# A graph, attention and expert layer on one core: the heads of VectorE's four build loops placed at fixed slots of the instruction memory

## The edit

The inner loop of `build` is opened with the call that takes, for each engine, the slot (0 to 255) of a fetch block of instructions at which the loop's first instruction is to lie. Passages 0 to 3 get the slots 0, 56, 128 and 184. The instructions of the body, their order and their waits are the same; the slots between the code ahead and the head are filled up, and a branch leads over them. TensorE's loops and every other loop are as they were.

```diff
@@ build of VectorE
                     off = [dve.snap(start[u] - lo * CK) for u in range(WB)]
-                    with dve.Fori(lo, hi) as p:
+                    with nc.Fori(lo, hi, engines=[mybir.EngineType.DVE], head_slot={mybir.EngineType.DVE: (0, 56, 128, 184)[g]}) as p:
                         for u in range(WB):
```

## The computation

```
xn = layernorm(x)                                   # x: 6250 x 256, float32
x  = x + gnn(xn) + mix(xn)                          # mix: linear attention with 8 heads, and an MLP
x  = x + ffn(layernorm(x))                          # the best 2 of 8 experts for each row

def gnn(h):                                         # three graph convolutions over 200000 edges
    for W, b, activation in layers:
        msg = (h * norm_src[:, None] @ W)[src]
        agg = segment_sum(msg, dst, num_segments=6250)
        h   = agg * norm_dst[:, None] + b           # and relu after the first two
```

## Where the time went without the edit

| | |
|---|---|
| time, median of 3 (lowest to highest) | 4980.21 us (4970.73 to 4987.05) |
| the profiled execution: its time, its span | 4977.19 us, 4975.6 us |
| granted TensorE clock, mean | 0.881 |
| busy share of the span | TensorE 84%, VectorE 51%, ScalarE 22%, GpSimd 11% |
| the build's inner loops, VectorE | from 287 to 1957 us |

### Profiler output for the unedited kernel

One profiled execution on the slowest core, in us unless ns is written; L12 is line 12 of the kernel. 1 busy time (PEld: TensorE's weight loads), 2 busy tenths in 40 slices (PEclk: granted clock), 3 DMA queues, 4 the chain that ended last, 5 costly groups with the idle time before them and its releaser, 6 DMA issues. The chain is left out here.

```text
span 4975.6 us, 91283 instructions
## 1 busy us (share of the span) xinstructions
PE 4174.5 (84%) x27769; PEld 3092.0 (62%) x27770; DVE 2517.9 (51%) x8274; ACT 1099.3 (22%) x2360; POOL 554.3 (11%) x641
## 2 busy tenths in 40 slices
PE   4967877777777776999989999599999805999997
PEld 3923333333333333888868888499999704888886
DVE  7999887887887767111131111255555632111111
ACT  1001122222222334000020000233333301333332
POOL 1000000000000000000000000023223353222221
PEclk7588887888788877999989999799999957999998
DMA  7000011101111112333323333233333332322223
GB/s 201 0 0 25 28 52 52 52 39 52 52 49 56 52 65 91 130 142 129 142 98 137 136 135 139 90 112 113 125 112 116 118 122 59 69 54 53 53 53 79
DMA packets 135404, 420.62 MB, mean 85 GB/s; under 512 B 24373, under 2 KB 82060, under 8 KB 128730
## 3 DMA queue, kind: packets, MB, share of 16 engines
q1 hardware_dynamic: 107658, 367.41, 20.9%
q0 software_dynamic: 26816, 51.08, 4.6%
q10 hardware_dynamic: 784, 0.79, 0.1%
HBM read 292.13 MB, written 133.51 MB: 86 GB/s over the span
## 5 line engine op out<-in xcount | busy, mean ns | idle before, releaser
L752 PE MATMUL bank<-xbuf,abuf 128*128 128x256 f16 (+1 forms) x7203 | 1619.8, 274 | 19.6 <-DMA abuf<-adj 11.0
L754 PE MATMUL bank<-xbuf,abuf 128*128 128x256 f16 x7203 | 1614.9, 273 | 0.1
L712 PE MATMUL bank<-xbuf 128*128 128x392 f16 x3264 | 993.0, 401 | 192.0 <-DVE xbuf L1178 185.5
L1178 DVE TENSOR_SCALAR xbuf<-xbuf 128x392 f16<-128x392 f16 x3264 | 1109.8, 387 | 3.3 <-issue 1.0
L712 PEld LDWEIGHTS bank<-xbuf 128*128 128x128 f16 x3264 | 327.2, 104 | 810.0 <-DVE xbuf L1178 733.6
L752 PEld LDWEIGHTS bank<-xbuf,abuf 128*128 128x128 f16 x7203 | 700.2, 97 | 143.9 <-ACT xbuf L954 19.8
L754 PEld LDWEIGHTS bank<-xbuf,abuf 128*128 128x128 f16 x7203 | 699.4, 97 | 104.0 <-issue 1.0
L1175 DVE TENSOR_TENSOR xbuf<-xbuf 128x256 f16<-128x256 f16 x1632 | 483.1, 296 | 292.8 <-issue 214.6
L919 ACT ACTIVATE abuf<-bank 128x392 f16<-128x392 f32 x784 | 326.4, 502 | 1145.8 <-PE bank L716 1145.8
L825 PE MATMUL bank<-abuf,xbuf 128*128 x1696 | 429.4, 381 | 11.4 <-issue 10.0
L832 PE MATMUL bank<-xbuf,abuf 128*128 128x256 f32 x1696 | 433.7, 383 | 0.0
(11 more groups left out here) (266 smaller groups left out, 3445.2 us busy)
## 6 DMA issues: line engine op xcount, KB each, us to landing
abuf<-adj SPq DMA_DIRECT2D x147, 800.0 KB, 5.9
abuf<-adj SPq DMA_DIRECT2D x147, 768.0 KB, 4.5
adj<-abuf SPq DMA_DIRECT2D x49, 1568.0 KB, 5.2
xbuf<-in_L_ffn_W_dram POOLq DMA_DIRECT2D x16, 1024.0 KB, 7.6
routed<-blank SPq DMA_DIRECT2D x1, 14706.0 KB, 51.8
abuf<-routed SPq DMA_DIRECT2D x54, 258.0 KB, 2.7
out_dram<-sums SPq DMA_DIRECT2D x1, 6250.0 KB, 22.0
nodes<-in_x_dram SPq DMA_DIRECT2D x1, 6144.0 KB
```

Source lines behind the costliest of these rows:

```text
L712: mm_ = pe.matmul(windows[u * PW + b][:, 0:HB], onehot_lo[:, u, :, k], onehot_w[:, u, k, b * HB:(b + 1) * HB], start=False, stop=False)
L752: return pe.matmul(acc[s][:, 0:wide_], a16[:, s, h, :], x_hi[:, h, 0:wide_], start=(h == 0), stop=(h == NT - 1))
L754: return pe.matmul(acc[s][:, 0:D], a16[:, s, h, :], x_lo[:, h, :], start=False, stop=False)
L1178: dve.tensor_scalar(onehot_w[:, u, k, :], iota_w, w_base[:, bass.ds(t * WPT + g * WB + u, 1)], key[:, bass.ds(q_ + k, 1)], ALU.add, ALU.is ...
```

## A guess before measuring

The prediction took VectorE to set the pace in the build. 55 us of saved gaps less 10 us for added branches gave 45 us off 4980, so 4935 us, range 4860 to 5030.

## On the chip

The edit hardly moved the run time (-0.37%).

The kernel takes 4962.4 us after the change (median of 10 runs, 4953.75 to 4968.15) against 4981.12 us of the kernel before in the runs beside it: a ratio of 0.9963, 95% interval 0.9952 to 0.9974, or 18.7 us less. The forecast was 45 us less.

A forecast was written before the change was run, and what follows sets the result against it.

The forecast's parts named there:

- The long gaps are fetches of instructions: VectorE's build loops: the gaps of 4.29 or 4.99 us and about 1.30 us in each two-tile round are instruction fetches.
- Half of the long gaps is saved, 55 us: VectorE's two long gaps a round in the build: half counted as saved by the new places, 55 us.
- The ceiling, 102 to 129 us: Most the change could save of VectorE's idle gaps above the usual 0.65 us: 129 us, or 102 to 119 by round.
- 196 branches at 0.05 us, 10 us: Build's inner loop entries: one added taken branch at each of 196, estimated 0.05 us each, costing 10 us.
- The slower side: Outer loop padded into one block more: another 4.3 us gap each round, 103 us, 5083 us; half likelier; slower chance 0.33.

## Looking back

### Why the prediction was right in its direction and too large

**The main cause.** A tile is built in four passages, each with one inner loop; a round of two tiles has passages 0 to 7, and passage 0 is the one behind the back edge. The long gap of each round is a fetch of instructions behind the outer loop's back edge, and the change doesn't take it away, because the loop's body still touches more blocks of instructions than stay loaded. The loop makes 24 rounds of two tiles and takes its back edge 23 times. The gap there fell only from 4.77 to 3.56 us, 23 x 1.21 = 28 us; the entries and waits of the first three passages lost 14 us more of idle time, and the five passages behind them gave 18 us back; the kernel became 18.7 us faster (4981.12 to 4962.4 us). What was to be had is shown by the kernel with only the landing place of the outer loop put at slot 0: the body, 268 instructions in the trace when each inner loop is counted once, then lies in three blocks of 128, nothing is fetched from round to round (14 packets in the whole span against 128), the gap is 0.09 us and the kernel is 92 us faster (ratio 0.9820, 0.9797 to 0.9844). With the last inner loop moved into a fourth block on top of that, 5 packets a round came back and the gain was gone (ratio 1.0007).

The sequencer (the part of VectorE that reads the instructions) at the back edge, as means over the 23 back edges, from its records:

| kernel | packets a round | start of the back edge's branch to the next instruction | register load | load to the loop's head | VectorE's gap |
|---|---|---|---|---|---|
| before | 5 | 3.57 us | 2.04 us | 0.26 us | 4.77 us |
| after | 6 | 2.81 us | 0.82 us | 1.57 us | 3.56 us |
| first of the eight heads alone | 5 | 3.16 us | 1.11 us | 1.32 us | 4.44 us |
| the other seven alone | 6 | 2.90 us | 0.82 us | 0.26 us | 2.36 us |
| outer head at slot 0 | 0 | 0.35 us | 0.82 us | 0.26 us | 0.09 us |
| outer head at 0, last loop in a fourth block | 5 | 2.85 us | 0.82 us | 0.26 us | 2.19 us |

From before to after the first wait is 0.76 us shorter, the register load 1.22 us shorter and the way to the loop's head 1.31 us longer. The rest of the 1.21 us, about 0.55 us, is that VectorE has more work left when the sequencer takes the branch: it ends 2.21 us behind the branch's start and not 1.65 us.

The Trainium skill, page "Runtime: NRT & Kernel Launch", section "Instruction fetch mechanics", says that each engine fetches ahead strictly in sequence, and that a taken branch to a place outside the two pages held must wait for a fetch. The traces agree: from the back edge's branch to the next instruction it is 2.81 to 3.57 us with fetches and 0.35 us without. The same section of the Trainium skill counts 256 instructions, 16 KiB, to a block that is refilled, and 32 KiB held in all. The traces here show packets of 8.2 KB (1.05 MB in 128), half of such a block, and what they show decides here. My reading, an estimate from the packets and the slots: four such packets are held, one of them fetched ahead. It fits all the runs: bodies that lie in three blocks of 128 are never fetched again, the one stretched into a fourth takes 5 packets a round, and the change's five (the piece ahead of the first head, and four halves of 128) take 6. Where the kernel before lies was not read from anywhere; by this reading its 5 packets say four blocks.

**"The long gaps are fetches of instructions": half right.** The prediction took two gaps of a round for fetches, one of 4.3 to 5 us and one of 1.30 us. The first is one: it vanishes in all three kernels in which no instruction is fetched from round to round (the outer head at slot 0, and one tile a round without and with slots: 0.02 to 0.09 us). The second isn't. In those kernels the same gap still measures 1.3 to 1.9 us, and its register load takes 2.2 to 2.6 us where others take 0.81 or 1.41 us. What makes that load long was not measured.

**"Half of the long gaps is saved, 55 us": the step that failed.** The half had no row of the trace behind it. The long gap at the back edge gave 28 us, and the gap of 1.30 us gave nothing: its mean went from 1.59 to 1.82 us, 5 us lost. So the two gave about 22 us and not 55. Another 14 us came off in passages 0 to 2, mostly from waits for TensorE in passage 2 (1.82 to 1.01 us) that paid for a later entry there (0.08 to 0.55 us). The ceiling, 102 to 129 us, was near: the kernel with only the outer head placed gained 92 us. It could have been seen before the run that the fetch would stay: the prediction itself said that a tile now fills a whole block and that the outer loop would cover more blocks and be fetched anew each round. A body that is fetched anew waits at its back edge; the slots could only change how long. That the kernel became faster at all was in part luck, for the prediction named no border whose moving would shorten a wait.

**Why the back edge got shorter at all.** Both parts of the change move borders. With the seven later heads placed and the first one not, the gap fell to 2.36 us though the back edge landed on the same code in the same place. What differs is the end of the round. In the kernel before two packets were asked for behind each back edge's branch (0.5 to 0.9 and 0.9 to 1.2 us after it), and the sequencer stopped 0.46 us just ahead of the loop's last two instructions. In the kernel with the seven heads and after the change there was one packet (0.9 to 1.2 us after the branch), and at the same place it took 0.07 us. With the first head alone placed there were again two packets, and a stop of 0.45 us a few instructions earlier. My reading is that before, the round's last few instructions reached just into another block, and the block behind that was being fetched, for nothing, when the back edge asked for its own. The packets and the stops agree with it in these four kernels; no run moves that border alone. The first head at slot 0 works against the gain: it puts a border between the landing place and the first loop, so a second wait comes in before the first one-hot (load to head 1.57 us against 0.26 us). Why the register load took 2.04 us before and 0.82 us after is open. In time the seven alone took 4948.2 us and the whole change 4962.4 us; their intervals (0.9917 to 0.9964, and 0.9952 to 0.9974) overlap by a little, and the build's length, 1637.7 against 1647.6 us, is from one trace each. So the seven alone are probably the better half, and the order isn't shown beyond doubt.

**"196 branches at 0.05 us, 10 us": too small.** After the change the sequencer's way from register load to loop head is 0.18 us longer at passages 1, 3, 5 and 7, and 0.51 us longer at passages 2 and 6, where the branch leads to another block; a part is hidden because the sequencer runs ahead of the engine. In VectorE's idle time passages 3 to 7 cost 0.80 us a round, 18 us in all. With no fetch in the way, one tile a round with slots and without, the gaps at the entries cost 22.0 us more and the waits for TensorE paid 16.2 us of it back, so that the build grew by 9.2 us. That this is near 10 us is chance: the price of an entry was larger, and the wait that paid it back wasn't in the sum.

**The slower side.** The price of a block more in every round, with the branch over filling into a block that isn't loaded, is real: where the last loop was pushed into a fourth block, that entry alone took 3.75 us a round. In the change the filling is short and the next block was already on its way, so passages 2, 4 and 6 had gaps of 0.04 to 0.55 us.

### What to carry to other kernels

When an engine has a long gap with nothing to wait for once in a round of an outer loop, count the packets of its instruction queue by the round. If they come in every round, count how many blocks of instructions the whole body spans, filling included, from the landing place of the back edge to the branch that closes the loop, and place or shorten that body until they stop; slots for the heads of inner loops stretch that body, and what they gained here (19 us for all, 31 us for the later seven) came from where the borders fell. In a sum for such a change, ask first whether the fetch disappears or is only moved: here the first, the outer loop's head at slot 0, was worth 92 us, and the second, slots for the inner loops, 19 us.

### What the runs showed of the hardware that was not expected

- The cost of a fetch has a cliff and not a slope: the same body of two tiles took 5 packets a round and a gap of 4.77 us at the back edge, or no packet and 0.09 us, by its place alone.
- After the change, at the heads at slots 128, 0 and 128 of passages 2, 4 and 6, a packet of the instruction queue starts about 2.1 us after the passage's register load begins, some 0.5 us after the head is reached, which looks as if the next block is asked for when a block is entered.
- Taking the gap at the back edge away (the outer head at slot 0) brought another: passage 1 of the first tile went from 0.74 to 1.70 us, with its register load from 1.41 to 2.54 us. The gap at the back edge shrank by 4.68 us, but the build by 88.5 us, or 3.7 us a round.
